# Offset rows stored to DRAM in four parts instead of two, the fourth from GpSimd's queue

**Profiler page.** One profiled execution on the slowest core, in us unless ns is written; L12 is line 12 of the kernel. 1 busy time (PEld: TensorE's weight loads), 2 busy tenths in 40 slices (PEclk: granted clock), 3 DMA queues, 4 the chain that ended last, 5 costly groups with the idle time before them and its releaser, 6 DMA issues. The chain is left out here.

```text
span 429.6 us, 13080 instructions; the slowest of 8 cores (411.9 to 429.6 us)
## 1 busy us (share of the span) xinstructions
PE 380.0 (88%) x5157; PEld 284.7 (66%) x5157; DVE 295.0 (69%) x784; ACT 263.0 (61%) x573; POOL 102.1 (24%) x166
## 2 busy tenths in 40 slices
PE   6887777798899899999887999999994989999996
PEld 6764554476677676666665777777663855777896
DVE  5752477575687787687775778887522879989871
ACT  4455777785577678787774778774201249744630
POOL 4433111322211322322313223222000720022000
PEclk9898985579699989999896999999999999999999
DMA  7977888999979899999999898996693100000002
GB/s 205 307 230 194 240 255 264 318 241 327 304 223 297 288 294 304 284 272 295 267 328 273 293 298 266 316 300 203 187 305 126 26 0 2 3 2 0 2 24 75
DMA packets 44701, 90.67 MB, mean 211 GB/s; under 512 B 7968, under 2 KB 20384, under 8 KB 44384
## 3 DMA queue, kind: packets, MB, share of 16 engines
q1 hardware_dynamic: 34624, 57.58, 40.6%
q0 software_dynamic: 10016, 32.25, 27.8%
HBM read 49.96 MB, written 39.58 MB: 208 GB/s over the span
## 5 line engine op out<-in xcount | busy, mean ns | idle before, releaser
L713 DVE CUSTOM_DVE_ANT_0 bias<-ap_s,bias 128x512 f32<-128x512 f32 x128 | 87.8, 686 | 47.0 <-issue 40.8
L667 POOL DMA_DIRECT2D bias<-offset_scratch x128 | 68.7, 538 | 198.5 <-DMA offset_scratch<-offs 167.5
L813 ACT ACTIVATE bias<-bias,a_low 128x512 f32<-128x512 f32 x128 | 92.4, 722 | 28.2 <-DVE a_low L713 27.3
L731 DVE COPY probs_turned<-ap_t 128x512 f32<-128x512 f32 x128 | 87.9, 687 | 1.8 <-PE ap_t L887 1.8
L950 PEld LDWEIGHTS ap_rel<-probs_turned,rel_w 128*64 128x64 f32 x1792 | 65.5, 144 | 33.1 <-issue 24.6
L867 PE MATMUL ap_r<-table,q_st 64*128 64x320 f32 (+2 forms) x192 | 73.0, 431 | 14.8 <-ACT offs L794 12.6
L950 PE MATMUL ap_rel<-probs_turned,rel_w 128*64 128x64 f32 x1792 | 82.3, 236 | 2.5 <-DVE a_picked L752 1.1
L878 PE MATMUL ap_s<-k_st,q_st 64*128 64x512 f32 x128 | 70.2, 548 | 7.1 <-DVE a_low L713 7.1
L887 PEld LDWEIGHTS ap_t<-identity,bias 64*128 64x128 f32 x1024 | 60.2, 151 | 19.0 <-issue 17.3
L887 PE MATMUL ap_t<-identity,bias 64*128 64x64 f32 x1024 | 64.5, 241 | 4.3 <-DVE probs_turned L731 2.5
L796 ACT ACTIVATE offs<-ap_r 128x640 f32<-128x640 f32 x64 | 44.8, 699 | 24.1 <-PE ap_r L867 21.4
(11 more groups left out here) (184 smaller groups left out, 560.7 us busy)
## 6 DMA issues: line engine op xcount, KB each, us to landing
offset_scratch<-offs SPq DMA_DIRECT2D x192, 144.0 KB, 5.7
bias<-offset_scratch POOLq DMA_DIRECT2D x96, 256.0 KB, 6.3
offset_scratch<-offs SPq DMA_DIRECT2D x64, 112.0 KB, 4.4
bias<-offset_scratch POOLq DMA_DIRECT2D x32, 192.0 KB, 4.7
rel_w<-in_table_v SPq DMA_DIRECT2D x8, 640.0 KB, 16.1
q_st<-q_scratch SPq DMA_DIRECT2D x16, 128.0 KB, 7.0
k_st<-k_scratch SPq DMA_DIRECT2D x16, 128.0 KB, 6.6
w_raw<-in_w SPq DMA_DIRECT2D x2, 1024.0 KB, 11.1
```

The lines of the kernel that those rows point to most:

```text
L667: pool.dma_start(bias[:, (STEPS * b + load) % BIAS_SLOTS, 0:moved(load // H)], bass.AP(offset_dram.tensor, offset_dram.offset + load % RD_ ...
L713: nc.vector.tensor_tensor_reduce(out=bias[:, place], in0=ps_s[:], in1=bias[:, place], scale=1.0, scalar=NEG, op0=ALU.add, op1=ALU.min, acc ...
L731: nc.vector.tensor_copy(probs_t[:, lb % 2, :, h].rearrange("p c (a l) -> p c a l", a=2), turned_halves.rearrange("p a c l -> p c a l")).th ...
L813: nc.scalar.activation(bias[:, place], bias[:, place], ACT.Exp, bias=low[:, place:place + 1], scale=-1.0, accum_out=sums[:, lb, h:h + 1]). ...
```

**Timings so far.**

- time, median of 3 runs: 437.84 us (436.76 to 437.96)
- time of the profiled execution: 431.69 us
- its span, slowest core (8 cores: 411.9 to 429.6 us): 429.6 us
- TensorE matmul busy: 380.0 us (88%)
- VectorE / ScalarE / GpSimd busy: 295.0 / 263.0 / 102.1 us
- bytes moved by DMA: 90.67 MB, mean 211 GB/s
- first and last store of offsets issued: 30.0 and 288.3 us

**Computes.**

```python
# B, L, D = 16, 512, 256; H = 16 heads of dk = 16; MAX_LEN = 256
rel_pos = jnp.arange(L)[None, :] - jnp.arange(L)[:, None] + (MAX_LEN - 1)
rel_k = relative_k[rel_pos]
rel_v = relative_v[rel_pos]
scale = 1.0 / np.sqrt(dk).astype(np.float32)
scores = jnp.einsum('bhld,bhrd->bhlr', Q, K) * scale
scores = scores + jnp.einsum('bhld,lrd->bhlr', Q, rel_k)
attn = jax.nn.softmax(scores, axis=-1)
out = jnp.einsum('bhlr,bhrd->bhld', attn, V)
out = out + jnp.einsum('bhlr,lrd->bhld', attn, rel_v)
...
x = x + _L0_attn_ref(_layernorm(x, axis=-1), ...)
x = x + _L0_xattn_ref(_layernorm(x, axis=-1), ctx_1024, ctx_1024, mask_BxSxS2_ik1, ...)
x = x + _L0_ffn_ref(_layernorm(x, axis=-1), ...)
```

**Patch.** A step's offsets are stored in 4 parts of 32 rows. Each part takes the columns its rows need: 32 + 512 = 544 where it was 64 + 512 = 576 (416 instead of 448 in blocks where 384 columns are moved). SyncE issues the first three; GpSimd issues the fourth in the slot of the step, ahead of its load of the step five earlier, after waiting for ScalarE's copy. The fourth part has semaphores of its own (`r_beside`), which the load, ScalarE's reuse of `offs` and the loads of the last phase wait for as well.

```diff
--- before.py
+++ after.py
@@ -65,8 +65,8 @@
 
 R_SLOTS, RD_SLOTS, BIAS_SLOTS = 6, 16, 10
 IN_FLIGHT = 8
-PARTS_STORED = 2
-WRITTEN = 16 * PARTS_STORED
+PARTS_STORED, SP_PARTS = 4, 3
+WRITTEN, WRITTEN_BESIDE = 16 * SP_PARTS, 16 * (PARTS_STORED - SP_PARTS)
 
 U_LOW = -MAXLEN
 U_HIGH = MAXLEN + P - 1
@@ -497,7 +497,7 @@
         q_loaded = shared.q_loaded
         k_loaded = [sem(f"k_loaded{i}") for i in range(CHUNKS)]
         r_psum, r_copied = sem("r_psum"), sem("r_copied")
-        r_written = [sem(f"r_written{i}") for i in range(IN_FLIGHT)]
+        r_written, r_beside = ([sem(f"{n}{i}") for i in range(IN_FLIGHT)] for n in ("r_written", "r_beside"))
         bias_loaded = [sem(f"bias_loaded{i}") for i in range(IN_FLIGHT)]
         rest_filled = sem("rest_filled")
         s_psum, s_added, exp_done = sem("s_psum"), sem("s_added"), sem("exp_done")
@@ -542,6 +542,12 @@
                 return ps_s[:].rearrange("p (a g h i) -> p a g h i", a=2, g=4, h=H)[:, m % 2]
             return ps_rel[:, m % 2]
 
+        def stored_part(r, part):
+
+            size = P // PARTS_STORED
+            rows = slice(part * size, (part + 1) * size)
+            return rows, slice(P - rows.stop, P - rows.stop + moved(r // H) + size)
+
         def row_half(h):
 
             return slice(64 * (h % 2), 64 * (h % 2) + 64)
@@ -568,6 +574,8 @@
 
             for done in r_written:
                 sp.wait_ge(done, WRITTEN * B * STEPS // IN_FLIGHT)
+            for done in r_beside:
+                sp.wait_ge(done, WRITTEN_BESIDE * B * STEPS // IN_FLIGHT)
             sp.dma_start(last.wo_t, io["wo_attn"]).then_inc(last.wo_loaded, 16)
             for dst, name in ((last.wk, "wk"), (last.wv, "wv")):
                 sp.dma_start(dst, io["cross_" + name]).then_inc(last.kv_loaded, 16)
@@ -635,10 +643,8 @@
                         sp.wait_ge(r_copied, STEPS * b + r + 1)
                         turns = (r - RD_SLOTS) // IN_FLIGHT + 1
                         need(sp, bias_loaded[i], 16 * (STEPS // IN_FLIGHT * b + turns), STEPS // IN_FLIGHT * least + turns)
-                        for part in range(PARTS_STORED):
-                            size = P // PARTS_STORED
-                            rows = slice(part * size, (part + 1) * size)
-                            columns = slice(P - rows.stop, P - rows.stop + moved(r // H) + size)
+                        for part in range(SP_PARTS):
+                            rows, columns = stored_part(r, part)
                             sp.dma_start(offset_dram[r % RD_SLOTS].rearrange("(p n) -> p n", p=P)[rows, columns],
                                          offs[rows, (STEPS * b + r) % R_SLOTS, columns]).then_inc(r_written[i], 16)
 
@@ -657,11 +663,22 @@
 
             def body(b, first, last, least):
                 for slot in range(STEPS):
-                    load, w = slot - READ_AFTER, slot - LAG
+                    r, load, w = slot, slot - READ_AFTER, slot - LAG
+                    if there(r, first, last):
+                        i = r % IN_FLIGHT
+
+                        pool.wait_ge(r_copied, STEPS * b + r + 1)
+                        turns = (r - RD_SLOTS) // IN_FLIGHT + 1
+                        need(pool, bias_loaded[i], 16 * (STEPS // IN_FLIGHT * b + turns), STEPS // IN_FLIGHT * least + turns)
+                        for part in range(SP_PARTS, PARTS_STORED):
+                            rows, columns = stored_part(r, part)
+                            pool.dma_start(offset_dram[r % RD_SLOTS].rearrange("(p n) -> p n", p=P)[rows, columns],
+                                           offs[rows, (STEPS * b + r) % R_SLOTS, columns]).then_inc(r_beside[i], 16)
                     if there(load, first, last):
                         i = load % IN_FLIGHT
                         need(pool, bias_loaded[i], 16 * (STEPS // IN_FLIGHT * b + load // IN_FLIGHT), STEPS // IN_FLIGHT * least + load // IN_FLIGHT)
                         pool.wait_ge(r_written[i], WRITTEN * (STEPS // IN_FLIGHT * b + load // IN_FLIGHT + 1))
+                        pool.wait_ge(r_beside[i], WRITTEN_BESIDE * (STEPS // IN_FLIGHT * b + load // IN_FLIGHT + 1))
 
                         need(pool, t_psum, STEPS * b + load - BIAS_SLOTS + 1, STEPS * least + load - BIAS_SLOTS + 1)
                         pool.dma_start(bias[:, (STEPS * b + load) % BIAS_SLOTS, 0:moved(load // H)],
@@ -784,6 +801,7 @@
                         before = r - R_SLOTS
                         turns = before // IN_FLIGHT + 1
                         need(act, r_written[before % IN_FLIGHT], WRITTEN * (STEPS // IN_FLIGHT * b + turns), STEPS // IN_FLIGHT * least + turns)
+                        need(act, r_beside[before % IN_FLIGHT], WRITTEN_BESIDE * (STEPS // IN_FLIGHT * b + turns), STEPS // IN_FLIGHT * least + turns)
                         if 0 <= before < H and moved(0) < S:
 
                             act.wait_ge(rest_filled, H * b + before + 1)
```

**After the run.** Run time went up by 1.8%.

The changed kernel takes 440.64 us (median of 4 runs, 439.51 to 441.74) where the kernel before takes 437.30 us (median of 4, 431.20 to 437.96). The ratio is 1.0178 with a 95% interval of 1.0134 to 1.0223: slower by about 1.8%, or 0.0178 x 431.7 = 7.7 us of the time profiled before. Ratios leave disturbed executions out, so this one differs from that of the medians (1.008), and since the profile of the last experiment's kernel is of a disturbed execution (438.95 us), only its steps 64 to 96 are used.

A forecast was written before the change was run, and what follows sets the result against it. The prediction took the DMA engines and TensorE as two limits side by side in the attention stage, with SyncE almost full. From 437.8 us it took 3 us for fewer bytes and added 5 us for later loads: 440.0 us, range 430 to 452.

The forecast's parts named there:

- Two limits side by side, DMA engines and TensorE: Attention stage, 180 to 220 us: DMA engines busy 0.97, TensorE 36.4 of 40 us, about 1.95 us a step.
- Three per cent fewer bytes are worth 3 us: Attention stage: 528 KB instead of 544 KB a step, up to 8 us if DMA alone set the pace, 3 us counted.
- SyncE is full to 258 of 259 us, yet no cost is counted: Attention stage: three issues a step at 597 ns, 229 us, plus 29 us for queries and keys; almost no room left.
- Loads leave one to two steps later, which costs 5 us: GpSimd's load behind a later copy: 51 of 128 loads about 1 us late, nine tenths absorbed, 5 us counted.
- The sum: Whole kernel: 437.8 - 3 + 5 = 440 us, a little slower; chance 0.52 of slower by over 0.3%.
- Two queues at once land earlier, 431 us: Attention stage rival: parts land earlier, fewer bytes shorten 6.3 us landings, giving 431 us; chance of over 0.3% faster 0.33.

The follow-up runs named there:

- the last experiment's kernel: The changed kernel with the 32 loads of the next batch's queries and keys issued by GpSimd instead of SyncE; 435.59 us, ratio 1.0031 to the kernel before.

**Why the forecast time was near and its reasons were not.**

The main cause of the slower time is SyncE's time for issuing. SyncE now issues three stores a step instead of two, and in the stretch where it also loads the next batch's keys and queries its issues take 2.14 us a step, against 1.92 us before and a pace of 1.96 us. As means over all cores and these steps it is 2.34 us against 2.01 us. SyncE falls behind: a step's first store left 4.7 us after ScalarE's copy instead of 2.5 us (at the worst step 7.6 us instead of 4.1 us). ScalarE may refill a place of `offs` only when the store of six steps earlier has landed; it stood idle for that 6.8 us instead of 2.3 us, and these 32 steps took 69.4 us instead of 64.9 us. With the key and query loads issued by GpSimd instead of SyncE and all else of the change kept, the steps took 64.5 us and the kernel's ratio fell from 1.018 to 1.003 [0.998, 1.008], in which no loss can be told. With three stores on SyncE and nothing changed on GpSimd, they took 72.3 us and the kernel 2.6% more. With four, 11.4% more. The place of the load in GpSimd's program costs nothing measurable alone but has a part in the loss beside the third store; why is open (below).

Point by point:

- **Two limits side by side, DMA engines and TensorE.** Right for the kernel before (DMA 0.97, TensorE 36.4 of 40 us), but incomplete. A third stood beside them in the stretch with key loads: SyncE at 2.01 us a step (1.92 us in a quick one) against 1.96 us. Before the change its lag of up to 4.1 us was still absorbed; one of 7.6 us was not. The prediction's two figures for a step don't agree either: 259 us for 128 steps is 2.02 us a step, not 1.95 us. SyncE's issues are not counted as busy, so no share of the page shows it; the gap from copy to first store, 2.5 us there and 0.2 us in the 16 steps before, does.
- **Three per cent fewer bytes are worth 3 us.** The bytes did fall, and transfers landed sooner (stores 4.2 us instead of 5.7 us, loads 5.7 us instead of 6.3 us). No gain in time shows: none of the kernels with smaller stores was measurably faster than before. A few tenths of a per cent hidden under other costs are not excluded.
- **SyncE is full to 258 of 259 us, yet no cost is counted.** This named the cause and then priced it at nothing. The sum used 597 ns an issue; 32-row stores took 423 ns (median), so over the whole stage SyncE was not as full as forecast: its issues came to 216 us, and it kept 26 us of spare time of the 52 us it had. But spare time over a stage doesn't help a stretch. This is the step that failed: the budget was added up over 259 us, and the stretch in which the 0.6 us loads fall was not looked at by itself. There the term is 4.5 us of the 7.3 us by which the last copy came later.
- **Loads leave one to two steps later, which costs 5 us.** The delay was seen: loads left 11.2 us after their step's copy instead of 8.2 us, and VectorE's waits for loads went from 15.0 to 27.9 us a core. Its price was wrong. GpSimd's wait for the later copy, put alone into the kernel before (loads left after 10.3 us), raised VectorE's waits to 23.3 us and left the time where it was (ratio 1.001 [0.996, 1.007]). With the key and query loads off SyncE, VectorE waited 9.4 us for loads in the stretch with key loads, against 6.4 us before the change, and the stretch was no longer. VectorE's waits had been read as a cost. In the changed kernel the place of the load does seem to matter: with it one slot earlier the ratio was 1.007 [1.004, 1.011] against 1.018 [1.011, 1.026], and what came back lay outside the stretch with key loads. Why the order costs there and not alone isn't settled. GpSimd's own store issue, 0.51 us ahead of each load, and SyncE's later stores both differ between the two kernels. The kernel with SyncE relieved kept the order and GpSimd's store and lost nothing measurable, which points to SyncE's late stores; an earlier load together with a relieved SyncE wasn't tried.
- **The sum.** 437.8 - 3 + 5 = 440 us against a measured 440.6 us: near in us, but by luck. The measured ratio is 1.018 where the sum makes it 1.005; the starting time of 437.8 us stood above the 431.7 us of the profiled execution and hid the difference; the gain of 3 us didn't show; and the 5 us were booked to the wrong engine.
- **Two queues at once land earlier, 431 us.** The parts did land earlier, but for that SyncE had to issue one transfer more a step, not one less, and the time went the other way.

The Trainium skill's page "DMA: Bandwidth & Descriptors", in the section "Issuing engines are not separate DMA queues", states that starting DMAs from several engines "will only save the time on the sequencer it takes to initiate the DMA, which is usually small relative to the DMA itself". By the first half the trace agrees: what decided here was the issuing time. By the second it agrees for one transfer, 0.42 us to issue and 4.0 us to land (medians on one core), but issues of one engine add up while landings overlap: three stores and a key load took SyncE 2.34 us, four stores 2.05 us, beside a step of 1.96 us.

**What to carry to other kernels.**

Splitting a transfer multiplies issues, and an issuing engine's time is in no busy share: lay its queue out step by step, in the stretch where it has the most other transfers, and compare the length of one step's issues with the pace. Here one store more a step turned 2.01 us into 2.34 us beside a pace of 1.96 us. Then ask how much lag the buffers take up: six places at 1.96 us a step allow 11.8 us from a copy to the landing of its store. And before a later transfer is priced by the waits it causes, put the wait alone into the kernel: here it added 8 us of waiting and no time.

**What the runs showed of the hardware.**

- How long SyncE takes to issue a store depends on what it issued right ahead, and not on the store's own size alone (medians over all cores). Behind a 64-row store a 64-row one took 597 ns and a 32-row one 528 ns; behind a 32-row store they took 453 and 423 ns. With a pause ahead it was 446 and 302 ns. The key load, the same transfer in all kernels, took 599 ns behind a 64-row store and 544 ns behind a 32-row one. Why was not tested.
- On GpSimd the 32-row store took 510 ns and the 128-row load 557 ns (means), so there the size hardly mattered.
- Four 32-row issues a step kept SyncE busy with 8.6 us of waits for copies left in the whole stage, and the stores of 68 KB landed in 3.4 us (median; 4.2 us with three on SyncE and one on GpSimd) while the kernel was 11% slower: short landings were no sign of a quick kernel.
